# A graph layer and a mixture of experts on one core: reordering the passage between the two

**Trace summary.** How to read it: one execution, slowest core, us unless ns; L and a number is a source line. 1 busy time by engine, 2 the same in 40 slices (tenths; PEclk the granted TensorE clock), 3 DMA queues, 4 the chain that set the end, 5 groups by cost and what they waited for, 6 DMA issues and landing times.

```text
span 426.9 us, 11721 instructions
## 1 busy us (share of the span) xinstructions
PE 410.0 (96%) x3386; PEld 400.4 (94%) x3386; DVE 323.4 (76%) x869; ACT 253.5 (59%) x606; POOL 289.8 (68%) x315
## 2 busy tenths in 40 slices
PE   9899999999999999989989999999999999999990
PEld 5699999999999999988989999999999999999990
DVE  4859988888888888877868776677677877786560
ACT  5854444444445555346476877677667766776660
POOL 5266788888888888877446666666666657666562
PEclk9999999999999999999999999999999999999996
DMA  7982444444444441137446454362253514221110
GB/s 258 332 287 102 150 148 150 150 149 142 150 147 149 150 150 51 51 114 226 127 123 213 149 177 138 102 206 87 83 193 99 173 62 125 84 87 37 49 51 3
DMA packets 40486, 57.86 MB, mean 136 GB/s; under 512 B 4734, under 2 KB 29182, under 8 KB 40448
## 3 DMA queue, kind: packets, MB, share of 16 engines
q1 hardware_dynamic: 29536, 35.22, 26.1%
q0 software_dynamic: 6624, 16.92, 11.1%
q10 hardware_dynamic: 4288, 5.25, 3.8%
HBM read 38.07 MB, written 20.62 MB: 137 GB/s over the span
## 4 chain that ended last, share of the span: by engine, by line
PE 55%; POOL 23%; issue 14%; DVE 4%; DMA 1%; POOLq 1%; ACT 1%; DVEq 0%; ACTq 0%
PE ao_ps L603 22%; PE pj_ps L592 11%; PE pi_ps L592 11%; POOL expert_rows L1204 10%; POOL x L1196 8%; PE zt_ps L582 3%; POOL rs L1179 3%; PE pi_ps L497 2%; PE pj_ps L497 2%; PE ao_ps L518 2%; DMA out<-y,tok 1%; PE zt_ps L425 1%; POOL x L1188 1%; POOL out L1161 1%; POOL ds L1184 1%
## 5 line engine op out<-in xcount | busy, mean ns | idle before, releaser
L1161 POOL DMA_INDIRECT out<-y,tok x72 | 75.5, 1048 | 65.6 <-DVE y L983 53.4
L1204 POOL DMA_INDIRECT expert_rows<-x,slot_i x64 | 69.0, 1078 | 18.4 <-issue 16.6
L966 DVE TENSOR_TENSOR hl_<-hr,hh 128x256 fp32r<-128x256 f32 x144 | 61.0, 426 | 23.8 <-ACT hh L757 19.5
L668 ACT ACTIVATE mj_h<-pj_ps,rs 128x264 fp32r<-128x264 f32 x64 | 30.7, 481 | 66.1 <-PE pj_ps L497 64.5
L754 ACT ACTIVATE hr<-pj_ps,b_t 128x256 f32<-128x256 f32 x72 | 34.2, 475 | 56.4 <-PE pj_ps L592 56.4
L518 PE MATMUL ao_ps<-mj_l,adj_h 128*128 128x264 f32 x256 | 65.5, 286 | 0.0
L518 PE MATMUL ao_ps<-mj_h,adj_h 128*128 128x264 f32 x256 | 65.5, 285 | 0.0
L1253 POOL TENSOR_TENSOR res<-rt,b_sb 128x512 f32<-128x512 f32 x33 | 42.8, 1296 | 17.5 <-DVE hl_ L966 10.7
L1196 POOL TENSOR_TENSOR x<-xin,mi 128x528 f32<-128x528 f32 x32 | 44.7, 1396 | 12.0 <-ACT xin L679 11.9
L518 PEld LDWEIGHTS ao_ps<-mj_l,adj_h 128*128 128x128 f32 x256 | 48.6, 190 | 0.0
L518 PEld LDWEIGHTS ao_ps<-mj_h,adj_h 128*128 128x128 f32 x256 | 48.5, 190 | 0.0
(11 more groups left out here) (184 smaller groups left out, 1347.3 us busy)
## 6 DMA issues: line engine op xcount, KB each, us to landing
rt<-expert_rows SPq DMA_DIRECT2D x38, 260.0 KB
xt<-x_t SPq DMA_DIRECT2D x16, 512.0 KB, 4.9
xin<-x SPq DMA_DIRECT2D x16, 512.0 KB, 4.0
stage<-L_ffn_W ACTq DMA_DIRECT2D x10, 512.0 KB, 4.4
stage<-L_ffn_W SPq DMA_DIRECT2D x6, 512.0 KB, 8.4
expert_rows<-filling SPq DMA_DIRECT2D x9, 260.0 KB
out<-y,tok POOLq DMA_INDIRECT x72
stage<-adj_t SPq DMA_DIRECT2D x2, 512.0 KB, 7.3
```

Of the source, the lines that this page charges most:

```text
L668: act.activation(mj_h[b % 2][:, t, :], pj_ps[t % 2][:, 0:GX], ACT.Identity, scale=rs1[b % 2][:, t:t + 1]).then_inc(s_mjh, 1)
L966: dve.tensor_tensor(hl_[:, c, :], hr[:, c, :], hh[:, c, :].bitcast(F32), ALU.subtract).then_inc(s_hl, 1)
L1161: pool.indirect_dma_start(out=out_rows, out_offset=bass.IndirectOffsetOnAxis(ap=tokens.bitcast(U32), axis=0), in_=values, in_offset=None, ...
L1204: pool.indirect_dma_start(out=rows, out_offset=bass.IndirectOffsetOnAxis(ap=slot_i[b % 2][:, t:t + 1].bitcast(U32), axis=0), in_=x1[b % X1 ...
```

**Timings so far.**

| what | value |
|---|---|
| median of 3 runs | 429.66 us (429.51 to 430.4) |
| the profiled execution's own time, its span | 428.65 us, 426.9 us |
| TensorE matmul busy | 410.0 us (96%) |
| granted TensorE clock from 182 to 187 us, 187 to 192, 192 to 197, 197 to 202 | 1.00, 0.86, 0.80, 1.00 of full speed |
| VectorE busy | 323.4 us (76%) |
| ScalarE busy | 253.5 us (59%) |
| GpSimd busy | 289.8 us (68%) |
| mean of one `hl_` subtraction on VectorE (L966) | 426 ns |
| mean of one scatter call on GpSimd (L1204) | 1078 ns |
| mean of one half addition `xin` + `mi` on GpSimd (L1196) | 1396 ns |

**Reference program.**

```python
def _L0_gnn_ref(x, adj, W, b):
    Wi, Wj = (W[:, :Din], W[:, Din:])
    mi = jnp.einsum('bkd,od->bko', x, Wi)
    mj = jnp.einsum('bkd,od->bko', x, Wj)
    a = adj.astype(x.dtype)
    deg = a.sum(axis=1)
    return deg[None, :, None] * (mi + b) + jnp.einsum('ij,bjo->bio', a, mj)

def _L0_ffn_ref(x, W1, b1, W2, b2, Wg, bg):
    xf = x.reshape(Bs * Ns, Ds)
    idx = jnp.argmax(xf @ Wg + bg, axis=-1)
    out = jnp.zeros_like(xf)
    for e in range(num_experts):
        h = jax.nn.relu(xf @ W1[e] + b1[e])
        y = h @ W2[e] + b2[e]
        out = jnp.where((idx == e)[:, None], y, out)
    return out.reshape(Bs, Ns, Ds)

x = x + _L0_gnn_ref(_layernorm(x, axis=-1), adj, L0_gnn_W, L0_gnn_b)
x = x + _L0_ffn_ref(_layernorm(x, axis=-1), L0_ffn_W1, ...)
```

**Patch.** The last half of the addition `x + mi` goes from GpSimd to VectorE, with a semaphore of its own. On TensorE the fourth aggregation of the last batch comes before the transposes of tile 0 and the ranks of the second-last batch; the ranks of the last batch go from behind the first chunk of tile 0's second layer to the middle of tile 1's first layer, and the matmul of the totals goes behind the transposes of tile 2. The second layer of tile 2 goes behind the load of the tile counts, and the transposes of tile 3 into it. The order on VectorE follows: the choice of the last batch comes after all four hidden chunks of tile 0, the low part of tile 1 before the slots of the last batch, the region ends and the table later, and the low part of tile 3 sooner. GpSimd scatters two tiles of the second-last batch, instead of one, ahead of the last inverse deviation.

```diff
@@ -228,7 +228,7 @@
         s_pj, s_pi = sem("products_j"), sem("products_i")
         s_mjh, s_mjl = sem("mj_high"), sem("mj_low")
         s_mi, s_xg = sem("mi_scaled"), sem("gate_columns_of_x")
-        s_q = sem("x_plus_mi")
+        s_q, s_q_last = sem("x_plus_mi"), sem("last_x_plus_mi")
         s_ao = sem("aggregated")
         s_x1 = sem("x1_written")
         s_no = sem("token_numbers_in_x1")
@@ -547,31 +547,28 @@
                         if s < B:
                             proj_j(s, t)
                             proj_i(s, t)
-                        if t == 2 and 2 <= s < B or t == NT - 1 and s == B:
+                        if t == 2 and 2 <= s < B:
                             ranks(s - 2)
-                        if t == NT - 1 and s == B:
-                            transpose_rows(0)
-                        if s <= B:
-                            agg(s - 1, t, parts)
+                        agg(s - 1, t, parts)
+                transpose_rows(0)
+                ranks(B - 2)
                 pe.wait_ge(s_xg, NT * B)
                 pe.wait_ge(s_mjl, NT * B)
                 pe.wait_ge(s_ewl, QUARTERS)
                 first_layer(0, 0)
                 pe.wait_ge(s_x1, NT * B)
-                second_layer(0, 0, range(1))
+                second_layer(0, 0, range(KH - 1))
+                transpose_rows(1)
+                second_layer(0, 0, range(KH - 1, KH))
+                first_layer(1, 0, range(HALF_H))
                 ranks(B - 1)
-                second_layer(0, 0, range(1, 2))
+                first_layer(1, 0, range(HALF_H, KH))
+                transpose_rows(2)
                 pe.wait_ge(s_seen, 2 * B)
                 pe.wait_ge(s_slot, 2 * B - 1)
                 pe.matmul(total_ps, ones_b[:], seen[B % 2][:], start=True, stop=True).then_inc(s_total, 1)
-                second_layer(0, 0, range(2, KH - 1))
-                transpose_rows(1)
-                second_layer(0, 0, range(KH - 1, KH))
-                first_layer(1, 0)
-                transpose_rows(2)
                 second_layer(1, 0)
                 first_layer(2, 0)
-                second_layer(2, 0)
 
             def transpose_rows(g):
 
@@ -582,9 +579,9 @@
                         m = pe.transpose(zt_ps[:, o:o + P], zn[:, t, d * P:(d + 1) * P], ident[:])
                 m.then_inc(s_zt, 1)
 
-            def first_layer(g, i):
+            def first_layer(g, i, chunks=range(KH)):
                 pe.wait_ge(s_zth, g + 1)
-                for c in range(KH):
+                for c in chunks:
                     for n, (w, zt) in enumerate(((w1_h[i], zt_h), (w1_l[i], zt_h), (w1_h[i], zt_l))):
                         if c == 0 and n == 2:
                             pe.wait_ge(s_ztl, g + 1)
@@ -614,7 +611,9 @@
             def all_experts():
                 pe.wait_ge(s_table, TABLE)
                 counts = [tiles for n in range(E // WORD) for tiles in tiles_of(pe, n)]
+                second_layer(EARLY - 1, 0, range(KH - 1))
                 transpose_rows(EARLY)
+                second_layer(EARLY - 1, 0, range(KH - 1, KH))
                 base = EARLY
                 for e in range(E):
                     pe.wait_ge(s_ewl, QUARTERS * e + QUARTERS // 2)
@@ -823,9 +822,19 @@
                 dve.scalar_tensor_tensor(mj_l[b % 2][:, t, :], pj_ps[t % 2][:, 0:GX], rs1[b % 2][:, t:t + 1],
                                          mj_h[b % 2][:, t, :].bitcast(F32), ALU.mult, ALU.subtract).then_inc(s_mjl, 1)
 
+            def add_mi(b, h):
+                ts = slice(h * HALF, (h + 1) * HALF)
+                dve.wait_ge(s_xg, NT * b + HALF * (h + 1))
+                dve.wait_ge(s_x[b % XINS], loads(b, XINS))
+                dve.wait_ge(s_sc[b % 2], scattered(b - X1S))
+                dve.tensor_tensor(x1[b % X1S][:, ts, 0:GX], xin[b % XINS][:, ts, :], mi[b % 2][:, ts, :], ALU.add).then_inc(s_q_last, 1)
+
             def add_x1(b, i):
                 dve.wait_ge(s_ao, NT * b + i + 1)
-                dve.wait_ge(s_q, 2 * b + i // HALF + 1)
+                if b == B - 1 and i >= HALF:
+                    dve.wait_ge(s_q_last, 1)
+                else:
+                    dve.wait_ge(s_q, 2 * b + i // HALF + 1)
                 dve.tensor_tensor(x1[b % X1S][:, i, 0:GX], ao_ps[i % 2][:, 0:GX], x1[b % X1S][:, i, 0:GX], ALU.add).then_inc(s_x1, 1)
 
             def statistics2(b, h):
@@ -1054,6 +1063,8 @@
                     find_slots(s - 2)
                 add_x1(s - 1, 2)
                 low_mj(s, 3)
+                if s == B - 1:
+                    add_mi(s, 1)
                 add_x1(s - 1, 3)
                 statistics2(s - 1, 1)
                 variance2(s - 1)
@@ -1061,34 +1072,33 @@
 
             dve.sem_inc(s_y, TH)
             add_x1(B - 1, 0)
+            add_x1(B - 1, 1)
             choose(B - 2)
             count_chosen(B - 2)
             shift2(B - 2)
-            add_x1(B - 1, 1)
-            statistics2(B - 1, 0)
             add_x1(B - 1, 2)
+            low_transposed(0)
             count_done(B - 2)
             find_slots(B - 2)
-            low_transposed(0)
             add_x1(B - 1, 3)
+            statistics2(B - 1, 0)
+            hidden_parts(0, range(1))
             statistics2(B - 1, 1)
             variance2(B - 1)
+            hidden_parts(0, range(1, KH))
             add_done()
-            hidden_parts(0, range(1))
             choose(B - 1)
             count_chosen(B - 1)
             shift2(B - 1)
-            hidden_parts(0, range(1, HALF_H))
+            low_transposed(1)
             find_slots(B - 1)
-            hidden_parts(0, range(HALF_H, KH))
-            region_ends()
-            low_transposed(1)
             dve.wait_ge(s_b2, 32)
             residual(0)
             finish_tile(0)
+            hidden_parts(1, range(KH))
+            region_ends()
+            low_transposed(2)
             make_table()
-            hidden_parts(1, range(KH))
-            low_transposed(2)
             residual(1)
             dve.wait_ge(s_pi, NT * B)
             split_quarter(1, 1, 0)
@@ -1096,10 +1106,10 @@
             hidden_parts(2, range(KH))
             residual(2)
             split_quarter(1, 1, 1)
+            low_transposed(3)
             finish_tile(2)
             for k in range(HALF_H, QUARTERS):
                 split_quarter(1, 1, k)
-            low_transposed(3)
             dve.wait_ge(s_table, TABLE)
             base = EARLY
             for e in range(E):
@@ -1218,13 +1228,12 @@
                     scale1(s + 1)
 
 
-            add_mi(B - 1, 1)
             scatter_rows(B - 3, range(1))
             scale2(B - 2)
             scatter_rows(B - 3, range(1, NT))
-            scatter_rows(B - 2, range(1))
+            scatter_rows(B - 2, range(HALF))
             scale2(B - 1)
-            scatter_rows(B - 2, range(1, NT))
+            scatter_rows(B - 2, range(HALF, NT))
             scatter_rows(B - 1)
 
 
```

**Estimate beforehand.** The rows of tile 4, loaded behind the last batch's scatter, were to set the end: TensorE's 2.7 us lead is spent waiting, the scatter moves 1.3 us back, sum +0.4 us; predicted 430.0 us, range 428.5 to 431.6.

**Effect.** The edit hardly moved the run time (+0.34%).

The change makes the kernel slower by a third of a per cent: median 431.38 us against 430.0 us of the kernel before (22 runs each), ratio 1.0034, 95% interval 1.0019 to 1.0048.

What follows compares the result with a forecast made beforehand.

Steps and rivals of the forecast that it cites:

- No change within 0.2%: Whole kernel: the measured time stays within 0.2% of the kernel before; chance 0.38, against 0.27 faster and 0.35 slower.
- The lead of TensorE: Passage from last batch to experts: the fourth aggregation fills a wait, tile 0's first layer keeps its clock; some 2.7 us.
- The delay of the slots: Last batch's scatter row numbers: they come at about 199.9 us instead of 197.3 us.
- the three reasons that were given: Late slots: choice behind four hidden chunks, tile 1's low part (0.69 us) first, ranks waiting for half a first layer.
- The delay of the scatter: GpSimd, busy until 198.35 us before: the last batch's scatter, and with it tile 4, moves about 1.3 us back.
- slack: Tile 3's second layer: with tile 4 about 1.3 us later, it starts at 218.75 us instead of 218.34 us.
- The other side: Early slots keep the scatter's old time; tile 3's second layer begins 0.9 us sooner, 428.8 us; chance of faster 0.27.

**Why the prediction was nearly right, and what it mis-sized.**

The prediction said that TensorE gains about 2.7 us early in the passage, that this lead is spent waiting for the rows of tile 4, and that the time comes out 0.4 us above the kernel before. It gave the time as 430.0 us in a range of 428.5 to 431.6 us. Measured were 431.38 us against 430.0 us: slower by 1.4 us (ratio 1.0034, interval 1.0019 to 1.0048). The time lies in the range and the mechanism held, but the loss was put at 0.4 us and is 1.4 us; a range 3.1 us wide took that in. No change within 0.2% was called likeliest, and that was wrong.

**The main cause.** The load of tile 4 goes out 2.8 us later in the passage than before (30.91 against 28.15 us behind the start of the last batch's first aggregation), because the change makes the last batch's slots (the row numbers of its scatter) and the table of tile counts late: the last scatter call comes 2.7 us later, the first fill store, which the table releases, 5.3 us. The loads wait for both; in the changed kernel the scatter ends last, and the same late scatter holds back the store of tile 0's output. With both orders put back and everything else of the change kept, the load went out at 28.19 us and the kernel took 429.33 us against 429.62 us, ratio 0.9998. With only the slots put back it took 1.0102, with only the table put back 1.0045 of the kernel before. One smaller edit was enough as well: with the ranks of the last batch ahead of tile 1's first layer instead of in its middle, the last scatter call came 1.0 us sooner than in the changed kernel and the kernel took 429.55 us, 0.9997 (0.9973 to 1.0021). That the late slots and table cost the time is shown by taking them away. How much time a microsecond of delay costs is not shown: in the one trace of that last kernel the load of tile 4 was still 2.2 us later than before.

**The lead of TensorE.** This step was right. The second layer of tile 0 started 2.4 us sooner (2.7 us were forecast), and the first layer of tile 0 ran with a granted clock of 1.00, where before the stretches from 187 to 197 us had 0.86 and 0.80 of 2.4 GHz. None of it reached the end: the loads of the tiles behind the third wait for the scatter, whose last call came 2.7 us later all the same.

**The delay of the slots.** Forecast were slots 2.6 us later; the trace has 3.1 us, 1.1 us of them because the choice began later (0.6 us were forecast) and 2.0 us because choice and slots lie further apart, as forecast. Of the three reasons that were given (the choice behind the hidden chunks, the low part of tile 1, half a first layer) the last was tested by itself: moving the ranks to ahead of that layer brought the last scatter call 1.0 us forward.

**The delay of the scatter: the mis-sized term.** Forecast were 1.3 us, since GpSimd had been busy before until 1.1 us behind the slots, and the first call was put right behind the slots. An idle GpSimd starts its first call 0.9 us behind them (slots until 201.38 us, call at 202.28 us); before, that start was hidden behind the calls of the batch ahead. These 0.9 us, with the 0.5 us by which the slots come later than forecast, make up the difference: the first call came 2.6 us later, the last 2.7 us, and tile 4's load 2.8 us, against 1.3 us forecast. Some 0.8 us of slack comes off, as forecast (0.9 us): the transposes of tile 5 are 2.0 us late where the load is 2.8 us late. Over the changed kernel and the six variants that were run the two differ by 0.7 to 0.9 us each time, which fits a passage that ends with the load of tile 4. In the changed kernel itself another limit falls together with it: there tile 3's first hidden chunk was ready (221.05 us) 0.3 us before TensorE, late from its wait of 3.58 us, came to it (221.34 us).

**What was left out.** The later table was not priced at all. In the changed kernel it hides just behind the scatter; with the slots put back alone it became the limit: the fill store went out at 21.64 us and the load of tile 3 at 25.32 us, hardly sooner than the 25.66 us of the changed kernel. The wait of 3.58 us ahead of tile 2's second layer and the throttled clock behind it (0.66 of 2.4 GHz from 212 to 217 us) were not foreseen either. They too come from the late scatter: GpSimd stores tile 0's output behind its last scatter call, so that VectorE, which needs the output tile free to finish tile 1, waited 3.61 us for that store (0.59 us before). Taking this wait away by itself gains nothing: with an output tile of its own for tile 1, TensorE waited 3.44 us for the rows of tile 3 instead, and the kernel took 434.99 us, 1.0145.

**The other side.** A scatter that keeps its old time was to bring 428.8 us, 0.9 us below the kernel before. With the old order of slots and table put back the passage in the profile is 0.9 us shorter, but the time measures as unchanged (0.9978 to 1.0017), so that gain is not shown.

The Trainium skill, "DMA: Bandwidth & Descriptors", section "Anatomy of one DMA — SWDGE (gpsimd) path", puts a DMA from GpSimd at about 2.0 us plus its bytes over 436 thousand per us, most of it until the write is confirmed. For one scatter call of 128 rows of 1,040 bytes that would be 2.3 us, as an estimate from the page; the trace has 2.97 us from the start of the last call to the release of the load, and the measurement decides.

What stays open is why the times do not follow the passage one for one. The run with the ranks ahead loses nothing, with a passage 1.4 us longer in its trace. The run with the slots put back alone (4.4 us slower) and the one with the second output tile (6.2 us) lose more than their passages show (2.1 and 3.5 us). For the slots put back alone the trace has the rest, 2.3 us, behind the passage, most of it (1.7 us) in two waits of TensorE for VectorE, which waited 3.04 and 2.48 us for the store of the tile before. What made these stores late is not known.

**What to carry to other kernels.**

When an engine gains time ahead of a data exchange through DRAM, follow the producer's side (choice, slots, scatter, store, load) before counting the gain: here 2.4 us of TensorE's lead were worth nothing, and with the slots 3 us later the kernel lost 1.4 us. When one load waits for two releasers, undo both in one experiment; here undoing either alone gained nothing (1.0102 and 1.0045 against 1.0034). And count the start of an engine that was never idle before: here the first call cost 0.9 us that had been hidden behind other calls.

**What the runs showed of the hardware.**

A GpSimd that waits for slots starts its indirect store 0.9 us behind them (202.28 against 201.38 us), while the calls in a row behind it start 1.27 to 1.43 us apart (0.97 to 1.13 us each and 0.30 us of issue).

While GpSimd ran two additions of 128 x 512 numbers without a pause (2.52 us), VectorE's cast of 128 x 256 numbers took 3.16 us; the same cast took 0.28 us just ahead of it. The Trainium skill, "Advanced Engine Details and Errata", section "VectorE Performance Modes", says that VectorE's second SBUF port is shared with GpSimd, so that two-port instructions of the one and instructions of the other block each other. The trace agrees: 3.16 us for 0.28 us of work, ending 0.17 us behind the second addition. In which mode the cast ran, no run here shows.
